# Shared, latent and router products as token heads and remainders, with two maxima fewer ahead of the scores

**Profile.** The page is one execution under the profiler, slowest core; times in us unless marked ns, Lnnn a source line. Parts: engine busy times, 40 slices in busy tenths (PEclk is TensorE's granted clock), DMA queues, the critical chain, the costliest instruction groups (busy, mean ns, idle before and its releaser), DMA issues.

```text
span 343.1 us, 6129 instructions
## 1 busy us (share of the span) xinstructions
PE 327.9 (96%) x2016; PEld 179.1 (52%) x2017; DVE 253.6 (74%) x311; ACT 219.0 (64%) x385; POOL 147.9 (43%) x144
## 2 busy tenths in 40 slices
PE   6899997998999999999999999999989999999994
PEld 2464564443333333433333333334878888888883
DVE  6457489688899999999999997193785756657123
ACT  1384213145888888888888889996665675666200
POOL 6208974143976030060603004143788844534062
PEclk9999999699999999999999999999999999999999
DMA  7843908349082196400013000744111111111044
GB/s 215 272 129 120 183 1 262 91 126 184 3 231 79 45 418 276 188 2 2 2 34 153 3 1 3 304 173 127 41 46 48 46 46 61 46 46 47 15 111 150
DMA packets 19590, 37.14 MB, mean 108 GB/s; under 512 B 4420, under 2 KB 11972, under 8 KB 18404
## 3 DMA queue, kind: packets, MB, share of 16 engines
q1 hardware_dynamic: 15312, 30.03, 27.6%
q0 software_dynamic: 1264, 4.06, 3.9%
q10 hardware_dynamic: 2992, 2.75, 2.6%
HBM read 26.39 MB, written 10.22 MB: 107 GB/s over the span
## 4 chain that ended last, share of the span: by engine, by line
PE 77%; DVE 9%; issue 6%; POOL 3%; DMA 2%; ACT 1%; POOLq 0%; ACTq 0%; DVEq 0%
PE ps L1214 21%; PE ps L1222 20%; PE ps L1058 7%; PE ps L1121 5%; PE ps L1324 5%; DVE negmax L646 4%; PE ps L1309 3%; PE ps L1306 3%; PE ps L1311 3%; POOL work L1020 2%; PE ps L1318 2%; DMA work<-sorted_y,dest_i 1%; PE ps L1100 1%; PE ps L1276 1%; PE ps L1045 1%
## 5 line engine op out<-in xcount | busy, mean ns | idle before, releaser
L646 DVE TENSOR_REDUCE negmax<-ps 128x1 f32<-128x1024 f32 x128 | 152.9, 1220 | 20.7 <-PE ps L1121 20.2
L522 ACT ACTIVATE probs<-ps 128x512 f32<-128x512 f32 x172 | 92.0, 601 | 13.6 <-PE ps L1214 10.1
L1121 PE MATMUL ps<-stacks 48*128 48x512 f32 x256 | 86.5, 452 | 4.1 <-DVE negmax L646 4.1
L1214 PE MATMUL ps<-stacks 50*128 50x512 f32 x256 | 88.7, 448 | 0.1
L1214 PEld LDWEIGHTS ps<-stacks 50*128 50x128 f32 x256 | 38.1, 184 | 58.9 <-ACT probs L522 35.2
L1222 PE MATMUL ps<-probs,v_ones 128*32 128x256 f32 (+1 forms) x568 | 51.8, 436 | 0.0
L522 ACT ACTIVATE resid<-ps 128x512 f32<-128x512 f32 x84 | 45.6, 603 | 7.7 <-PE ps L1214 6.6
L995 POOL TENSOR_TENSOR staged<-arena,staged 128x1024 fp32r<-128x1024 f32 x15 | 35.6, 2373 | 31.2 <-ACT staged L550 31.2
L1121 PEld LDWEIGHTS ps<-stacks 48*128 48x128 f32 x256 | 35.6, 188 | 16.4 <-DVE negmax L646 12.9
L550 ACT CAST staged<-arena 128x1024 fp32r x30 | 31.2, 1044 | 12.5 <-PE ps L1311 12.4
L1058 PE MATMUL ps<-work 128*128 128x512 f32 x64 | 35.1, 668 | 0.9 <-ACT probs L511 0.9
(11 more groups left out here) (146 smaller groups left out, 399.8 us busy)
## 6 DMA issues: line engine op xcount, KB each, us to landing
arena<-gate_up SPq DMA_DIRECT2D x8, 1024.0 KB, 6.7
arena<-down SPq DMA_DIRECT2D x8, 512.0 KB, 7.9
parts_k<-parts SPq DMA_DIRECT2D x8, 256.0 KB
parts_q<-parts SPq DMA_DIRECT2D x8, 256.0 KB
sorted_x<-den POOLq DMA_DIRECT2D x1, 1920.0 KB, 8.4
tile_x<-sorted_x SPq DMA_DIRECT2D x15, 128.0 KB, 2.0
sorted_y<-probs ACTq DMA_DIRECT2D x15, 128.0 KB, 1.7
stacks<-parts_k SPq DMA_DIRECT2D x6, 256.0 KB, 4.3
```

The lines of the kernel that those rows point to most:

```text
L522: nc.scalar.activation(probs_of[step % 3][:, j, :], ps[:, ring_bank(e), :], ACT.Exp, scale=HD ** -0.5).then_inc(ring_read, 1)
L646: nc.vector.tensor_reduce(negmax[:, c, side, 4 * jj + qt:4 * jj + qt + 1], ps[:, 2 + 2 * (i % 2):4 + 2 * (i % 2), :], AX.XY, ALU.max, nega ...
L1121: last = pe.matmul(ps[:, 2 + 2 * (n % 2) + kh, :], q_stack[rows, g, c, jj, qt * P:(qt + 1) * P], k_stack[rows, g, jj, kh * HALF:(kh + 1) * ...
L1214: pe.matmul(ps[:, ring_bank(e), :], k_stack[rows, g, j % SLOTS, kt * P:(kt + 1) * P], q_stack[rows, g, c, j % SLOTS, :], start=True, stop= ...
```

**Old kernel.**

| | before |
|---|---|
| measured time, median of 3 (range) | 343.86 us (343.85 to 345.53) |
| profiled execution, time / span | 344.85 us / 343.1 us |
| TensorE busy | 327.9 us (96%) |
| VectorE busy | 253.6 us (74%) |
| ScalarE busy | 219.0 us (64%) |
| GpSimd busy | 147.9 us (43%) |
| chain that ended last | TensorE 77%, VectorE 9%, issue 6%, GpSimd 3%, DMA 2% |

**Computes.**

```python
xn = layernorm(x)                                    # [1024, 256]
q_lat, kv_lat = xn @ Wq_down.T + bq_down, xn @ Wkv_down.T + bkv_down     # 64 wide
q_half, k_half = q_lat @ Wq_up.T + bq_up, kv_lat @ Wk_up.T + bk_up       # 128 wide
q, k = cat(q_half, rotary(q_half)), cat(k_half, rotary(k_half))          # 16 heads of 16
v = kv_lat @ Wv_up.T + bv_up
attn = softmax(q @ k.T / 4) @ v @ Wo.T + bo
logits = xn @ router_w.T                             # 8 experts
xr = xn * sigmoid(top logit)                         # for the expert chosen
routed = (up(xr) * silu(gate(xr))) @ down            # 8 experts, 512 wide
shared = silu(xn @ shared_gate_w) * (xn @ shared_up_w) @ shared_down_w   # 512 wide
out = x + attn + shared + routed
```

**Patch.**

- The latents and the shared products are no longer float32 products of `x_t`. ScalarE copies the transposed tokens from PSUM as FP32R heads (`x_head`), VectorE subtracts the heads from PSUM and writes the remainders (`x_low`); the weights get heads and remainders as well (ScalarE, VectorE and GpSimd). Each float32 matmul becomes three FP32R matmuls: head by head, head by remainder, remainder by head.
- The router's product stays float32, on heads and then remainders, in four strips of 32 rows of one bank, all eight matmuls in one place; eight products with a selecting matrix then add the two sets k and turn the logits.
- 24 instead of 26 maxima stand ahead of the scores, so 52 loop steps instead of 51 hold two. The order of the front changes on all engines: the turned logits come after the fourth pair of maxima, the value tiles one pair later, the routing's VectorE operations behind the value tiles, and the loads of weights are issued in another order.

```diff
-AHEAD = 26
+AHEAD = 24
...
+        x_head = [nc.alloc_sbuf_tensor_at(f"x_head{c}", [P, KH, HALF], F32R, offset=(resid_at, den_at + 4 * T)[c]) for c in range(2)]
+        x_low = nc.alloc_sbuf_tensor_at("x_low", [P, KH, T], F32R, offset=work_at + 4 * 4 * T)
+        gate_head = nc.alloc_sbuf_tensor_at("gate_head", [P, KF, KH, P], F32R, offset=resid_at + 4 * T)
+        up_head = nc.alloc_sbuf_tensor_at("up_head", [P, KF, KH, P], F32R, offset=den_at)
+        sgu_head = (gate_head, up_head)
+        sgu_low = nc.alloc_sbuf_tensor_at("sgu_low", [P, KH, GU], F32R, offset=work_at + 4 * 2 * T)
...
+        def fine(w, a, b):
+
+            return sgu[:, :, w * F:(w + 1) * F].rearrange("p k (n c) -> p c k n", c=KF)[:, a:b]
+
+        def fine_low(w, a, b):
+            return sgu_low[:, :, w * F:(w + 1) * F].rearrange("p k (n c) -> p c k n", c=KF)[:, a:b]
...
+            nc.scalar.copy(lat_parts[:, 0, :, :], lat_wt).then_inc(lat_head_ready, 1)
             for c in range(2):
+                for k in range(KH):
+                    act.wait_ge(xt_psum, 2 * c + k + 1)
+                    nc.scalar.copy(x_head[c][:, k, :], ps[:, 2 * c + k, :]).then_inc(x_head_ready, 1)
+
+            def latents(c):
                 act.wait_ge(lat_psum, c + 1)
                 nc.scalar.activation(lat[:, c * HALF:(c + 1) * HALF], ps[:, 4 + c, :], ACT.Identity,
                                      bias=lat_bias[:, 0:1]).then_inc(lat_ready, 1)
+
+            act.wait_ge(latb_in, 16)
+            latents(0)
+            act.wait_ge(sgu_in, 16)
+            for w in range(2):
+                nc.scalar.copy(sgu_head[w][:, 0:1, :, :], fine(w, 0, 1)).then_inc(first_heads, 1)
+            latents(1)
...
+            gate_out(0)
+            up_out(0)
             turned_copy(0)
             turned_copy(1)
+            gate_out(1)
             turned_copy(2)
             turned_copy(3)
-            shared_unit(1)
-            for c in range(2):
-                act.wait_ge(lgt_psum, c + 1)
-                nc.scalar.copy(logit_t[0:E, c * HALF:(c + 1) * HALF], ps[0:E, 6 + c, :]).then_inc(lgt_ready, 1)
+            up_out(1)
...
-            for hf in range(2):
-                dve.wait_ge(xt_psum, 2 * hf + 2)
-                nc.vector.tensor_copy(x_t[:, 1, hf * HALF:(hf + 1) * HALF], ps[:, 2 * hf + 1, :]).then_inc(xt_ready_v, 1)
+            for c in range(2):
+                for k in range(KH):
+                    dve.wait_ge(x_head_ready, 2 * c + k + 1)
+                    nc.vector.tensor_tensor(x_low[:, k, c * HALF:(c + 1) * HALF], ps[:, 2 * c + k, :], x_head[c][:, k, :].bitcast(F32),
+                                            ALU.subtract).then_inc(x_low_ready, 1)
...
+            for w in range(2):
+                nc.vector.tensor_copy(sgu_head[w][:, 1:KF, :, :], fine(w, 1, KF)).then_inc(more_heads, 1)
+                dve.wait_ge(more_heads, w + 1)
+                nc.vector.tensor_tensor(fine_low(w, 1, KF), fine(w, 1, KF), sgu_head[w][:, 1:KF, :, :].bitcast(F32), ALU.subtract).then_inc(more_lows, 1)
+            nc.vector.tensor_tensor(both_k, ident.rearrange("p (c k d) -> p c k d", c=2, k=KH)[:, :, 0, 0:E],
+                                    ident.rearrange("p (c k d) -> p c k d", c=2, k=KH)[:, :, 1, 0:E], ALU.add).then_inc(both_k_ready, 1)
...
+            def front_pair(n):
+                row_max(n, n // 16, n % 16)
+                row_max(n + 1, n // 16, n % 16 + 1)
+
+            for n in range(0, 8, 2):
+                front_pair(n)
             dve.wait_ge(lg_psum, NT)
             nc.vector.tensor_copy(lg, ps[:, 6, 0:NT * E].rearrange("p (t e) -> p t e", t=NT)).then_inc(lg_ready, 1)
-            for n in range(10, 12):
-                row_max(n, 0, n)
+            front_pair(8)
             dve.wait_ge(vw_in, 32)
             dve.wait_ge(ones_ready, 2)
             dve.wait_ge(ones_in, 32)
             v_out(0)
             v_out(1)
+            front_pair(10)
+            v_out(2)
+            v_out(3)
+            front_pair(12)
+            v_out(4)
+            v_out(5)
+            front_pair(14)
+            negmax_cut(0, 0)
+            negmax_turn(0)
+            v_out(6)
+            v_out(7)
             dve.wait_ge(lg_ready, 1)
             nc.vector.tensor_reduce(top, lg, AX.X, ALU.max).then_inc(top_ready, 1)
             dve.wait_ge(top_ready, 1)
             route(nc.vector.tensor_tensor(pick, lg, top.unsqueeze(2).to_broadcast([P, NT, E]), ALU.is_equal))
-            for n in range(12, 14):
-                row_max(n, 0, n)
-            v_out(2)
-            v_out(3)
+            front_pair(16)
             route(nc.vector.tensor_tensor(pick2, pick, weight_of, ALU.mult))
             route(nc.vector.tensor_reduce(pickmax, pick2, AX.X, ALU.max))
-            for n in range(14, 16):
-                row_max(n, 0, n)
-            v_out(4)
-            v_out(5)
-            negmax_cut(0, 0)
-            negmax_turn(0)
             route(nc.vector.tensor_tensor(onehot, pick2, pickmax.unsqueeze(2).to_broadcast([P, NT, E]), ALU.is_equal))
             nc.vector.tensor_copy(onehot_bf, onehot.rearrange("p t e -> p (t e)")).then_inc(onehot_ready, 1)
-            for n in range(16, 18):
-                row_max(n, 1, n % 16)
-            v_out(6)
-            v_out(7)
-            for n in range(18, 20):
-                row_max(n, 1, n % 16)
+            front_pair(18)
+            front_pair(20)
             dve.wait_ge(rank_psum, 1)
             nc.vector.tensor_copy(ranks.rearrange("p a t e -> p (a t e)"), ps[:, 7, 0:2 * NT * E]).then_inc(ranks_ready, 1)
-            for n in range(20, AHEAD):
-                row_max(n, 1, n % 16)
+            front_pair(22)
...
+            pool.wait_ge(lat_head_ready, 1)
+            nc.gpsimd.tensor_tensor(lat_parts[:, 1, :, :], lat_wt, lat_parts[:, 0, :, :].bitcast(F32), ALU.subtract).then_inc(lat_low_ready, 1)
...
+            nc.gpsimd.memset(router_strips, 0.0).then_inc(router_set, 1)
+            for w in range(2):
+                pool.wait_ge(first_heads, w + 1)
+                nc.gpsimd.tensor_tensor(fine_low(w, 0, 1), fine(w, 0, 1), sgu_head[w][:, 0:1, :, :].bitcast(F32), ALU.subtract).then_inc(first_lows, 1)
+            pool.wait_ge(router_in, 16)
+            pool.wait_ge(router_set, 1)
+            nc.gpsimd.tensor_copy(router_strips[:, :, 0:E], router_t).then_inc(router_ready, 1)
...
-            pe.wait_ge(latw_in, 32)
+            pe.wait_ge(lat_low_ready, 1)
             for c in range(2):
-                pe.wait_ge(xt_ready_a, c + 1)
-                pe.wait_ge(xt_ready_v, c + 1)
                 for k in range(KH):
-                    last = pe.matmul(ps[:, 4 + c, :], lat_wt[:, k, :], x_t[:, k, c * HALF:(c + 1) * HALF],
-                                     start=(k == 0), stop=(k == KH - 1))
+                    pe.wait_ge(x_head_ready, 2 * c + k + 1)
+                    for part in range(2):
+                        pe.matmul(ps[:, 4 + c, :], lat_parts[:, part, k, :], x_head[c][:, k, :], start=(k == 0 and part == 0), stop=False)
+                for k in range(KH):
+                    pe.wait_ge(x_low_ready, 2 * c + k + 1)
+                    last = pe.matmul(ps[:, 4 + c, :], lat_parts[:, 0, k, :], x_low[:, k, c * HALF:(c + 1) * HALF], start=False, stop=(k == KH - 1))
                 last.then_inc(lat_psum, 1)
...
-                if i == 0:
-                    pe.wait_ge(sgu_in, 16)
+                if k == 0 and u == 0:
+                    pe.wait_ge(first_heads, w + 1)
+                    pe.wait_ge(first_lows, w + 1)
+                if k == 0 and u == 1:
+                    pe.wait_ge(more_heads, w + 1)
+                    pe.wait_ge(more_lows, w + 1)
                 if k == 0 and n >= 2:
                     pe.wait_ge(gu_read, n if n == 2 * NT - 1 else n - 1)
-                last = pe.matmul(ps[:, SHARED_BANKS[n], :], sgu[:, k, w * F + fc:(w + 1) * F:KF], x_t[:, k, c * HALF:(c + 1) * HALF],
-                                 start=(k == 0), stop=(k == KH - 1))
+                bank, head = ps[:, SHARED_BANKS[n], :], sgu_head[w][:, fc, k, :]
+                pe.matmul(bank, head, x_head[c][:, k, :], start=(k == 0), stop=False)
+                pe.matmul(bank, head, x_low[:, k, c * HALF:(c + 1) * HALF], start=False, stop=False)
+                last = pe.matmul(bank, sgu_low[:, k, w * F + fc:(w + 1) * F:KF], x_head[c][:, k, :], start=False, stop=(k == KH - 1))
...
-            def router_product(c):
-                pe.wait_ge(turned_ready, 3 + c)
-                for k in range(KH):
-                    last = pe.matmul(ps[0:E, 6 + c, :], router_t[:, k, :], x_t[:, k, c * HALF:(c + 1) * HALF],
-                                     start=(k == 0), stop=(k == KH - 1))
+            def router_products():
+
+                pe.wait_ge(turned_ready, 3)
+                pe.wait_ge(router_ready, 1)
+                for low in range(2):
+                    for c in range(2):
+                        for k in range(KH):
```

(129 more changed lines are left out.)

13 lines of the change are left out of this document (1 added, 12 removed).

**Effect.** Change in run time: +3.0%.

| | before | after |
|---|---|---|
| measured time, median (range) | 344.3 us (343.85 to 345.53) | 357.87 us (352.62 to 360.78) |
| ratio, 95% interval | | 1.030 (1.021 to 1.039) |
| profiled execution, time / span | 344.85 / 343.1 us | 358.57 / 356.8 us |
| mean granted clock of the profiled execution | 0.99 | 0.947 |
| start of the score loop, in the profiled execution | 73.4 us | 71.4 us |

The changed kernel is slower by 3%. Its four executions differ more than those of before, and the granted clock goes with them (0.965 in the shortest, 0.943 in the longest); the profile is of one of the long ones, and the ratio is that of the two shorter ones.

The account below looks back on a forecast made before the run. With cheaper shared products VectorE was to become the front's limit, at about 3.3 us a pair of maxima instead of 3.56. Gains less losses were summed to about 5.5 us less: 338.4 us, range 334.5 to 343.0 us.

Parts of the forecast that it names:

- The moved maxima: Score loop: the two maxima moved into it give back at most TensorE's 0.73 us for one pair.
- Taking the pair out of the front: Front, before the score loop: one pair of maxima fewer there saves about 3 us.
- An earlier loop start should come through to the end.: After the front: what follows the loop is unchanged, so an earlier loop start should shorten the whole kernel.
- The rival: Front: TensorE idles more, its clock falls longer, a pair's work doubles to over 4 us; some 347 us; slower: chance 0.13.
- The weight splits: VectorE ahead of the first maximum: the splits mostly fit its idle time there.
- The first two sizes: Front: six FP32R shared matmuls take 1.4 us, not 2.04; latents on 12 fast matmuls bring about 0.7 us.
- 1.4 forecast: Front, TensorE: six FP32R shared matmuls take 1.4 us, where two float32 ones take 2.04 us.
- 3.3 forecast: Front: a pair of maxima costs about 3.3 us instead of 3.56, giving 2 us over eight or so pairs.
- The router's part: Front: doubled float32 router products in one place and costlier turning of the logits lose an estimated 1 to 2 us.
- The 1 us of the shared products in the first loop steps: First steps of the score loop: four shared matmuls there give about 1 us.

**Why the prediction was wrong.**

The prediction was a gain of 5.5 us, to 338.4 us in a range of 334.5 to 343.0; measured were 357.87 us against 344.3. Its own terms add up to a little less, 4.0 to 5.0 us (2, 3, 0.7 and 1 us gained, 0.73 and 1 to 2 us lost); that does not change the outcome.

**The main cause.** The change spoils the score loop, not the front. Of the 13.7 us by which the profiled execution grew, 8.3 us lie in the loop's first block of eight steps, where TensorE's clock fell to 1.2 GHz at 87.4 us and stayed there for 20.5 us, and 7.0 us in later blocks, most of it in five waits of 1.0 us for loaded maxima. Both appear with 24 instead of 26 maxima ahead of the scores: in the kernel before, that alone made 354.9 us of 344.8 (ratio 1.030, that of the whole change), with the same five waits and, in its profiled execution, a first block of 35.9 us instead of 26.2, at a clock of 0.68. The parts are not additive: with 26 put back the changed kernel still took 352.6 us, because its first block fell to the lower clock too (30.7 us, clock 0.78) and its front was no shorter. These are single traces: in that of the changed kernel the clock was low for 37.5 us in all, in two other executions, estimated from their mean clocks of 0.965 and 0.957, for 25 and 31 us. The clock's share was smaller in them, and where it fell no trace shows.

**The moved maxima were to give back at most 0.73 us.** This step failed. They were priced by TensorE's work for a pair, and that price was right: the seventh block, which now has four steps with two maxima instead of three, grew by 0.8 us. But the loop also has a deadline: a block's maxima must be reduced, turned and loaded before its first score. The turn of the third block's maxima and its first score, in the kernel before, and then in the kernel before with 24 ahead and VectorE's routing operations moved back behind three maxima of the loop:

```profile
111.89 0.20 DVE L662 STREAM_TRANSPOSE negmax_turns<-negmax_parts 128x32 f32<-128x32 f32 x1
119.71 0.49 PE L1214 MATMUL ps<-stacks 50*128 50x512 f32 x1
```

```profile
111.79 0.20 DVE L662 STREAM_TRANSPOSE negmax_turns<-negmax_parts 128x32 f32<-128x32 f32 x1
118.30 0.50 PE L1213 MATMUL ps<-stacks 50*128 50x512 f32 x1 [1.01 <-DMA stacks<-negmax_turns]
```

Before, the turn came 12.3 us behind the start of the second block (99.59) and the third block began without a wait. With 24 ahead it came 14.7 us behind that start (97.12), and the loads and the first score took another 6.5 us, 21.2 us in all against the 20.1 us of a block. So five blocks waited 1.0 us each. In that run, where the first block stayed at 26.2 us and at the full clock, the later blocks cost 6.1 us (21.2 instead of 20.1 us, five times, and 0.8 us).

**Taking the pair out of the front was to save about 3 us.** It saved less. At the end of the old front VectorE took up a pair of maxima about every 2.95 us (67.49, 70.45, 73.40 us). With one pair fewer the shared products that had stood beside it are still to be done, and the last pair of maxima there took 4.4 to 4.5 us, so that 1.5 us were saved. With the routing moved as well, the loop did start 2.5 us earlier, but there the front's clock was low for 3.4 us instead of 6.8; with 24 ahead alone, and 6.8 us at the lower clock as before, it started 1.3 us earlier. In the changed kernel, with its shorter products, the last pairs took 3.7 us with 24 ahead and 5.9 us with 26, so the pair saved 2.2 us.

**"An earlier loop start should come through to the end."** It did not: the loop started 2.0 us earlier and the kernel ended 13.7 us later. In the first steps of the loop VectorE's routing and ScalarE's waits for the last shared units leave TensorE idle in short pieces. With 26 ahead in the old kernel the routing comes behind three maxima, beside the last shared products; with 24 it comes behind five, when these products are over. Moving it behind three maxima, with nothing else, took the first block from 35.9 to 26.2 us in the profiled executions and the median from 354.9 to 351.7 us. This makes the routing's place a likely start of the fall for the old products. It is not shown to be the start, since the trace is that of one execution, at a clock of 0.993, and the other three had 0.974 to 0.983; and it is not the only one, since in the changed kernel with 26 ahead the clock fell with the routing behind three maxima as well, after waits of 0.93 and 1.27 us.

**The rival was named, but in the wrong place.** The prediction's way to slower was a lower clock in the front, for some 347 us. The front did run at a mean clock of 0.86 instead of 0.93. With three more matmuls in each pair of shared products it rose to 0.96, and yet the time was 362.2 us, because the loop's first block remained at 0.72 and the five waits stayed. So the front's clock is not what made the kernel as slow as it was. It did cost time there: with 26 maxima in each, the front from the first scores to the loop took 48.6 us before the change at 0.93, 49.7 us with the new products at 0.86, and 47.4 us with the new products and the added matmuls at the full clock.

**The weight splits were to fit VectorE's idle time.** They did not. Four operations of 768 elements took 1.52 to 1.57 us each, and the small operation behind them 1.20 us (0.17 to 0.18 us in the traces with added matmuls), 7.2 us in all from 21.1 to 28.3 us, where 3.98 us had been free; the first maxima started at 28.26 instead of 25.58 us. The first fall of the clock, for 6.8 us, came with TensorE's idle time of 2.30 us behind them.

**The shared products, the latents and the router.** The first two sizes were nearly right. A pair of shared products took 1.6 us (38.82 to 40.42) against 1.4 forecast, pairs with value tiles came every 3.1 to 3.2 us against 3.3 forecast and 3.6 before, and the first scores for maxima came 0.8 us earlier. At the lower clock a pair took 2.8 us (33.51 to 36.30), which is more than the 2.04 us that the float32 products took at the full clock. The router's part was forecast to lose 1 to 2 us and gained 0.5: its products took 1.86 us in one place instead of twice 1.81, and the turning of the logits 1.81 us instead of 0.59. The 1 us of the shared products in the first loop steps cannot be read, since with the new products that block had either a lower clock or added matmuls in every run.

**A third cost stayed hidden.** The change also issues the second load of maxima ahead of the loads of the third group's rows, which so fall into the time of the tokens' scatter. As long as the loop was late anyway it cost little: with 26 ahead and no added matmuls GpSimd waited 6.95 us for the scatter, and the blocks still took 20.1 us. With 26 maxima and three more matmuls in each pair of shared products, which kept the clock up to there, it came out: GpSimd waited 6.20 us for the scatter, TensorE 2.89 us for the maxima behind it, and the kernel took 357.7 us; with the old order of stores and loads besides, and nothing else changed, 345.8 us. Thus the loop's lead, the clock and the loads, put right together, take the loss away. Whether the new products would reach the forecast with a clock kept up without idle matmuls stays open; it was not tried.

The Trainium skill's page "TensorE: Matmul & The Clock Gate" says in its Part 1, on the clock gate, that the low clock is the default and that activity releases it. The trace agrees on the two levels (windows at 1.00 and 0.50). It differs on the way back: in 20.5 us of work that is recorded without a break the clock did not come back.

**What to carry to other kernels.**

When work is moved out of a front into a loop, price it by the loop's deadline (here reduce, turn, load, then first score), and not by the engine time it adds: one step of lead was worth 6.1 us, the work 0.8 us, and the front got back only 1.5 us. Where the granted clock already falls behind a wait, as it did in the front of the kernel before, a faster product or a later side task on another engine can cost more than it saves, so look first for the places where TensorE will wait, above all at the seam between two stages. Then test such a constant alone on the old kernel: here one constant of a long change carried as much loss as all of it.

**What the runs showed of the hardware.**

- The clock came back later in the loop than in the front. In the front, and in the loop's first steps with shared products among the scores, low stretches lasted 3.4 or 6.8 us; in the loop behind the last shared products, between scores and value products, 13.7, 20.5, 23.9, 23.9 and 23.9 us in five traces, with TensorE recorded as busy without a break from at most 0.3 us behind the fall. Why it comes back later there is not settled.
- A fall needs no long gap: at 87.4 us the idle times just before were 0.78 and 0.19 us. The Trainium skill's page "TensorE: Matmul & The Clock Gate" says in the section "A second HAM failure mode: psum-queue depth-cycling" that frequent small idle times between groups of matmuls can throttle the array; this fall agrees. But such idle times do not always bring one: in the kernel before, 0.82, 0.93 and 0.71 us between 73.8 and 84.7 us brought none. Behind the eight float32 matmuls of 8 columns that turn the logits (1.95 us from 41.08) the clock was low as well, for 3.4 us from 43.0, with no idle time recorded.
- Eight float32 router matmuls in four strips of 32 rows took 1.86 us (36.96 to 38.82), two without strips 1.81 us (32.61 to 34.42 in the kernel before), all at the full clock.
- VectorE took 1.52 us to copy 768 elements of a row that lie four apart, and 0.42 us for 512 that lie together, 2.0 against 0.8 ns for one. Which part of that the distance has was not measured by itself.
